# Plane loads and result stores of the mixing stage sent through GpSimd's queue

### Which function is being tuned?

```python
# x: (32, 64, 128, 128) fp32; weights: (4, 64, 64, 16, 65) real and imaginary
v = group_norm(x, 32 groups)
f = rfft2(v, norm='ortho')[:, :, :64, :]              # 64 x 65 modes
f = f.reshape(B, C, 4, 16, 65)                        # 4 heads of 16 rows
g = einsum('bihxy,hioxy->bohxy', f, w_real + 1j * w_imag)
out = x + irfft2(pad(g), s=(128, 128), norm='ortho') + bias
```

### What does the change do?

The plane loads and result stores of the mixing stage are issued by GpSimd (`pool.dma_start`) instead of SyncE (`sp.dma_start`), in the same order and behind the same waits. SyncE's and ScalarE's queues then carry only weights in this stage, once the first planes are loaded. A semaphore counts what one queue sends, so the first planes, still issued by SyncE and ScalarE, get semaphores of their own. SyncE's loads of x for the last stage (the third and fourth) get a wait for the end of the mixing.

```diff
--- before.py
+++ after.py
@@ -192,6 +192,7 @@
 
         w_loaded = [sem(f"w_loaded{s}") for s in range(2)]
         pl_loaded = [sem(f"pl_loaded{s}") for s in range(2)]
+        first_loaded = [sem(f"first_loaded{s}") for s in range(2)]
         pl_dve = sem("pl_dve")
         pl_act = sem("pl_act")
         mix_done = sem("mix_done")
@@ -322,13 +323,13 @@
             def load_planes(q, h):
 
                 src = f_dram[bass.ds(q, 1), :, :, h * KG:h * KG + KG].rearrange("q r c k g m -> (q r c) (k g m)")
-                sp.dma_start(planes[:, h].rearrange("p k g y b -> p (k g y b)"), src).then_inc(pl_loaded[h], 16)
+                sp.dma_start(planes[:, h].rearrange("p k g y b -> p (k g y b)"), src).then_inc(first_loaded[h], 16)
 
             def load_first(c, g):
 
                 src = f_dram[0, 0, c, 0:KG, g].rearrange("c k g m -> c k (g m)")
                 dst = planes[c, 0, :, g].rearrange("p k g y b -> p k (g y b)")
-                sp.dma_start(dst, src).then_inc(pl_loaded[0], 16)
+                sp.dma_start(dst, src).then_inc(first_loaded[0], 16)
 
             def load_g3(t, s):
 
@@ -336,16 +337,6 @@
                     for r in range(2):
                         src = g_dram[s, :, bass.ds(t * OQ + o, 1), r].rearrange("k o m -> k (o m)")
                         sp.dma_start(g3[r::2, s, o].rearrange("p b y -> p (b y)"), src).then_inc(g3_loaded[s], 16)
-
-            def store_g(i, m):
-                copied = (i * BODY2 + m + 1) * G_ACT
-                sp.wait_ge(g_dve, copied)
-                sp.wait_ge(g_act, copied)
-                if isinstance(i, int) and i == 0 and m < 2:
-                    sp.wait_ge(bias_added, m + 1)
-                dst = g_dram[m % 2, bass.ds((i * 2 + m // 2) * WK, WK)].rearrange("k o r m -> (k o) (r m)")
-                sp.dma_start(dst, g_st[:, m % 2].rearrange("p n y -> p (n y)")).then_inc(g_stored[m % 2], 16)
-
 
             end = NH - 1
             for j in range(BODY1 - 4):
@@ -379,9 +370,6 @@
                 elif m == BODY2 - 2:
                     load_x3(0, 0)
                     load_x3(0, 1)
-                if m % 2 and not last:
-                    load_planes(i + 1, m // 2)
-                store_g(i, m)
                 if last and m == BODY2 - 2:
                     sp.wait_ge(g_stored[0], 16 * (NQ // 2))
                     load_g3(0, 0)
@@ -410,6 +398,7 @@
                 sp.wait_ge(o_added, i * BODY3 + (j + 1) * UC3)
                 sp.dma_start(rows(out, i, j, 0, UB), x3[:, j]).then_inc(stored[j], 16)
 
+            sp.wait_ge(mix_done, NQ * GPQ)
             for j in range(2, XS3):
                 load_x3(0, j)
             sp.wait_ge(g_stored[1], 16 * (NQ // 2))
@@ -539,6 +528,35 @@
             add_dc(NH - 1, BODY1)
 
 
+            def load_planes(q, h):
+
+                src = f_dram[bass.ds(q, 1), :, :, h * KG:h * KG + KG].rearrange("q r c k g m -> (q r c) (k g m)")
+                pool.dma_start(planes[:, h].rearrange("p k g y b -> p (k g y b)"), src).then_inc(pl_loaded[h], 16)
+
+            def store_g(i, m):
+                copied = (i * BODY2 + m + 1) * G_ACT
+                pool.wait_ge(g_dve, copied)
+                pool.wait_ge(g_act, copied)
+                if isinstance(i, int) and i == 0 and m < 2:
+                    pool.wait_ge(bias_added, m + 1)
+                dst = g_dram[m % 2, bass.ds((i * 2 + m // 2) * WK, WK)].rearrange("k o r m -> (k o) (r m)")
+                pool.dma_start(dst, g_st[:, m % 2].rearrange("p n y -> p (n y)")).then_inc(g_stored[m % 2], 16)
+
+            def send(i, m, last=False):
+
+                if m % 2 and not last:
+                    pool.wait_ge(mix_done, (i * BODY2 + m + 1) * GPQ)
+                    load_planes(i + 1, m // 2)
+                store_g(i, m)
+
+            for m in range(BODY2):
+                send(0, m)
+            with pool.Fori(1, ITER2 - 1) as i:
+                for m in range(BODY2):
+                    send(i, m)
+            for m in range(BODY2):
+                send(ITER2 - 1, m, last=True)
+
             pool.wait_ge(own_max_ready, 2)
             nc.gpsimd.partition_all_reduce(all_max, own_max, P, bass.bass_isa.ReduceOp.max).then_inc(all_max_ready, 1)
 
@@ -623,7 +641,10 @@
             def build(i, s, n):
 
                 if n == 0:
-                    dve.wait_ge(pl_loaded[s], (i + 1) * 16 + (0 if s else FIRST_PARTS))
+                    if isinstance(i, int) and i == 0:
+                        dve.wait_ge(first_loaded[s], 16 if s else 16 + FIRST_PARTS)
+                    else:
+                        dve.wait_ge(pl_loaded[s], i * 16)
                 wait(dve, mix_done, (i * BODY2 + s * 2 - 1) * GPQ + n + 1)
                 y = slice(n * GK, n * GK + GK)
                 nc.vector.tensor_scalar(planes[0:C, 2, :, :, y].rearrange("p k g y b -> p (k g) (y b)"),
@@ -780,7 +801,7 @@
 
                 src = f_dram[0, 1, c, 0:KG, g].rearrange("c k g m -> c k (g m)")
                 dst = planes[C + c.start:C + c.stop, 0, :, g].rearrange("p k g y b -> p k (g y b)")
-                act.dma_start(dst, src).then_inc(pl_loaded[0], 16)
+                act.dma_start(dst, src).then_inc(first_loaded[0], 16)
 
             def free_x1(j):
                 act.wait_ge(t_done, ((NH - 1) * BODY1 + j + 1) * QUADS)
@@ -809,7 +830,10 @@
             def build(i, s, n):
 
                 if n == 0:
-                    act.wait_ge(pl_loaded[s], (i + 1) * 16 + (0 if s else FIRST_PARTS))
+                    if isinstance(i, int) and i == 0:
+                        act.wait_ge(first_loaded[s], 16 if s else 16 + FIRST_PARTS)
+                    else:
+                        act.wait_ge(pl_loaded[s], i * 16)
                 wait(act, mix_done, (i * BODY2 + s * 2 - 1) * GPQ + n + 1)
                 y = slice(n * GK, n * GK + GK)
                 nc.scalar.activation(planes[C:P, 2, :, :, y].rearrange("p k g y b -> p (k g) (y b)"),
```

### Where does the old version spend its time?

The page is one execution under the profiler, slowest core; times in us unless marked ns, Lnnn a source line. Parts: engine busy times, 40 slices in busy tenths (PEclk is TensorE's granted clock), DMA queues, the critical chain, the costliest instruction groups (busy, mean ns, idle before and its releaser), DMA issues.

```text
span 2863.8 us, 90475 instructions
## 1 busy us (share of the span) xinstructions
PE 2278.8 (80%) x39552; PEld 2178.8 (76%) x39552; DVE 1612.8 (56%) x2374; ACT 1105.2 (39%) x1169; POOL 293.9 (10%) x1435
## 2 busy tenths in 40 slices
PE   6999999999999834445545544459989898998989
PEld 6999999999999834444444444459979797887978
DVE  5555555556555334454545444437766576666767
ACT  3545555455454424334333433333323232232323
POOL 2233233233332100000000000000000000000000
PEclk9999999999999967565676667669999999999999
DMA  7767777668767888998999999889999999999998
GB/s 204 202 200 214 235 212 207 194 199 237 225 199 207 166 278 293 339 298 296 302 323 315 295 330 306 275 311 338 380 377 348 334 382 335 372 336 337 387 334 305
DMA packets 385286, 818.30 MB, mean 286 GB/s; under 512 B 9744, under 2 KB 140816, under 8 KB 370576
## 3 DMA queue, kind: packets, MB, share of 16 engines
q1 hardware_dynamic: 318608, 741.88, 77.3%
q10 hardware_dynamic: 66272, 70.29, 8.7%
HBM read 541.60 MB, written 270.53 MB: 284 GB/s over the span
## 4 chain that ended last, share of the span: by engine, by line
PE 75%; issue 12%; DMA 10%; ACT 1%; ACTq 1%; SPq 1%; DVE 0%; POOL 0%; POOLq 0%
PE ps L972 18%; PE ps L882 16%; PE ps L895 16%; PE ps L984 13%; PE ps L947 12%; DMA wring<-L_conv_weights_imag_dram 6%; DMA wring<-L_conv_weights_real_dram 1%; PE ps L906 1%; DMA f_spectrum<-arena 1%; DMA g_spectrum<-arena 1%; ACTq L783 1%; ACT arena L815 1%; DMA arena<-f_spectrum 0%; DMA wring<-in_x_dram 0%; DMA arena<-g_spectrum 0%
## 5 line engine op out<-in xcount | busy, mean ns | idle before, releaser
L947 PE MATMUL ps<-arena,wring 128*32 128x64 f32 x16640 | 435.0, 292 | 469.3 <-issue 350.5
L947 PEld LDWEIGHTS ps<-arena,wring 128*32 128x32 f32 x16640 | 409.0, 167 | 495.2 <-issue 487.6
L972 PE MATMUL ps<-tab,arena 128*64 128x128 f32 x8192 | 519.0, 280 | 73.1 <-issue 60.2
L882 PE MATMUL ps<-tab,wring 128*128 128x128 f32 x4096 | 539.5, 278 | 13.3 <-ACT arena L748 11.7
L861 ACT ACTIVATE arena<-ps,small 128x1024 f16<-128x1024 f32 x256 | 285.3, 1114 | 661.6 <-PE ps L972 661.6
L972 PEld LDWEIGHTS ps<-tab,arena 128*64 128x64 f32 x8192 | 455.3, 140 | 101.5 <-issue 75.6
L895 PE MATMUL ps<-tab,arena 128*128 128x130 f32 x4096 | 522.0, 275 | 1.3 <-issue 1.3
L759 ACT ACTIVATE arena<-ps,stat 128x390 f32<-128x390 f32 (+1 forms) x384 | 341.8, 891 | 449.7 <-PE ps L895 449.7
L703 DVE SCALAR_TENSOR_TENSOR arena<-ps,small,arena 128x1024 f16<-128x1024 f32 x256 | 328.7, 1284 | 326.4 <-ACT arena L861 326.4
L882 PEld LDWEIGHTS ps<-tab,wring 128*128 128x128 f32 x4096 | 496.8, 193 | 13.6 <-issue 13.6
L895 PEld LDWEIGHTS ps<-tab,arena 128*128 128x128 f32 x4096 | 489.7, 191 | 1.5 <-issue 1.4
(11 more groups left out here) (34 smaller groups left out, 331.0 us busy)
## 6 DMA issues: line engine op xcount, KB each, us to landing
wring<-in_x_dram SPq DMA_DIRECT2D x128, 1024.0 KB, 14.0
out_dram<-wring SPq DMA_DIRECT2D x63, 2048.0 KB, 15.8
wring<-L_conv_weights_real_dram SPq DMA_DIRECT2D x32, 2080.0 KB, 18.0
wring<-L_conv_weights_imag_dram ACTq DMA_DIRECT2D x32, 2080.0 KB, 22.0
g_spectrum<-arena SPq DMA_DIRECT2D x32, 2080.0 KB, 22.9
arena<-g_spectrum SPq DMA_DIRECT2D x128, 520.0 KB, 12.4
f_spectrum<-arena SPq DMA_DIRECT2D x30, 2080.0 KB, 13.4
arena<-f_spectrum SPq DMA_DIRECT2D x15, 4160.0 KB, 27.8
```

The costliest lines, as they stand in the source:

```text
L882: ins = nc.tensor.matmul(ps_t[n][:, c * P:c * P + P], x1[j % XR][:, 4 * n + c], dft_h, start=True, stop=True)
L947: ins = nc.tensor.matmul(ps_g[(m * GPQ + n) % 4][OH * k:OH * k + OH, y - n * GK], w_sb[:, m % 2, :, k * KY + y], planes[:, s::2 - s, k, :, ...
L972: ins = nc.tensor.matmul(ps_v[n % 2][KH * r:KH * r + KH, b, :, o], g3[:, s, o, n * CB + b, r:r + KH], table.rearrange("p (h m) -> p h m", ...
```

### How fast was the old version?

| | |
|---|---|
| time, median of 3 runs | 2864.99 us (2862.04 to 2868.56) |
| profiled execution, its time | 2865.57 us |
| its span | 2863.8 us |
| TensorE matmuls busy | 2278.8 us (80%) |
| mixing stage | about 1040 to 1887 us |
| stretch 1600 to 1860 us: TensorE busy, granted clock, DMA share, GB/s | 130.27 us, 0.68, 0.91, 303 |
| stretch 1360 to 1440 us: the same | 40.40 us, 0.65, 0.98, 314 |
| stretch 1040 to 1120 us: the same | 39.37 us, 0.69, 0.86, 291 |
| packets on the instruction queue, 1040 to 1900 us | 138, 2.26 MB |
| chain of waits, 1030 to 1900 us: TensorE, issue, imaginary weights | 38.6%, 32.3%, 19.8% |
| DMA engines around 1572 to 1578 us and 1603 to 1608 us | nearly idle (22 to 39 and 128 GB/s) |

### What happened to the run time?

The edit cost 0.74% of the run time.

The changed kernel takes 2887.05 us (median of 4 runs, 2876.96 to 2891.08) against 2864.14 us (2862.04 to 2868.56, 4 runs) for the kernel before. The ratio is 1.0074, 95% interval 1.006 to 1.0089: about 21 us slower. The profiled execution took 2876.96 us, the lowest of the four, with a span of 2875.4 us against 2863.8 us.

What follows compares the result with a forecast made beforehand. TensorE in the mixing stage was taken as held by issue gaps (339.7 us) and by data traffic (0.90 to 0.98 of DMA time). Seven plane-load tiles at 2 us more gave 2865 + 14 = 2879 us, range 2830 to 2930.

Steps and rivals of the forecast that it cites:

- Slower, by 14 us, at 2879 us: Whole kernel: 2865 + 14 = 2879 us, the loss lying in the mixing stage; chance of slower 0.50, same 0.15.
- slack: Mixing stage: plane load has two tiles against 29.4 us to landing, store about one against 24.2 us; sooner releases nothing.
- The real weights were said to land as late as the imaginary ones: Mixing stage: weights have one tile; imaginary half waited on up to 35 us after issue, real half would share that.
- TensorE's issue gaps: Mixing stage: 339.7 us idle in 106 pieces, taken for instruction fetches; instruction packets would wait behind one more stream.
- The 14 us: Mixing stage: total loss, from 2 us more in each of seven plane-load tiles.
- 2 us in each of seven tiles: Plane-load tiles of the mixing stage: 2 us more each, a quarter of the 8.2 us between the two tile kinds.
- The other side: Mixing stage: packets stop blocking SyncE's ring, DMA idle shrinks, plane-load tiles gain 4 us each, 2837 us; faster 0.35.
- idle stretches given for it: Before a tile boundary in the mixing stage: 5 us in which the DMA engines lie idle, said to shrink.

### Why was the prediction right on the time and wrong on the mechanism?

The main cause of the measured loss: the same weights take more DMA engine time. Planes and stores, sent through a third queue, are over before the weights are, so the end of each weight load, when one of the two weight streams is finished before the other, travels with nothing beside it. A 1040-byte packet of weights takes about 94 ns when its stream moves alone, and about 50 ns beside the other weight stream or beside planes. Over 28 tiles of the mixing stage, one weight stream moved alone in 80 us before and in 166 us after, while it moved beside planes or stores, with no second weight stream, in 175 us before and 6 us after. The share of weight packets above 75 ns went from 14% to 21%, and their mean from 57.8 to 60.4 ns. That is 433.0 - 414.0 = 19.0 us more engine time for weights, 6.0 us less for planes and stores, and 3.1 us more of the rest (length less DMA time), against 16.2 us more length (the remaining 0.1 us is instruction packets and rounding).

How far this is shown: that a lone stream is slow was shown with both weight halves put in one queue, which gave 94 ns for a packet and 3051.5 us, 6.3% slower, from the same bytes. That the ends left alone make the change's loss is the account of its trace, and other orders of the same transfers fit it in part. With planes and stores still in GpSimd's queue but the planes sent after the weights, there were 87 lone microseconds and the kernel took 2855.7 us, 0.44% faster than before. With the planes sent at once and the store held until the weights had landed, there were 166, and it took 2893.8 us, 1.0% slower. But with the planes alone in GpSimd's queue there were only 91, and the kernel still took 2882.4 us, 0.43% slower; that loss has another source, which was not found.

On TensorE's side the same loss is an exchange: 51.5 us more of waits for weights, 40.5 us less of issue gaps (idle time without a visible cause), and 5.4 us more of matmul time at a slightly lower granted clock (0.64 against 0.66), in a stage that ends 18.5 us later.

Point by point:

- Slower, by 14 us, at 2879 us: measured 2887 us, about 21 us by the ratio. The direction was right and the forecast was two thirds of the loss.
- Planes and stores were said to have slack, so that landing them earlier releases nothing: right as far as the traces show. They land about 10 us earlier, and the stage is no shorter.
- The real weights were said to land as late as the imaginary ones beside a plane load: right as an event (32 and 35 us after issue), and TensorE did wait more for weights, 81.0 us in place of 29.5 us. As a price it does not hold by itself. With the real weights put behind planes and store in SyncE's own queue, TensorE waited 62.6 us for them in the profile, and the kernel took 2867.8 us, ratio 0.9994: 31 us of issue gaps had gone in exchange. What the prediction lacks is the engine time of the weights, which it took as unchanged because the bytes are.
- TensorE's issue gaps, taken without proof for instruction fetches that would wait behind one more stream, were to grow: in the change this step failed. They fell from 350.5 to 310.0 us, from 3.2 to 3.0 us each. What they are was guessed rightly: 111 of 127 pauses before end within 2 us after a 16 KB instruction packet, and with both weight halves in one queue the gaps grew to 543.3 us (4.6 us each), 192.8 us more, where the stage took 185.2 us more.
- The 14 us were put together as 2 us in each of seven tiles beside which planes are loaded. Those tiles did not lengthen (415.2 us for fourteen, 418.4 before); the tiles behind them did, by 1.4 us each (379.6 against 360.2 us). And seven plane loads were counted where there are fourteen, as the stage has sixteen pairs of tiles and not eight. That the sum came near is luck: a too large price per pair (2 us against 1.2 us) met a too small count.
- The other side, in which idle time of the DMA engines before a tile's end is gained, did not come: length less DMA time was 61.5 us, 58.4 before. One of the two idle stretches given for it was none: from 1603 to 1608 us of the kernel before, the DMA engines moved 419 GB/s, and only from 1572 to 1578 us were they nearly idle (30 GB/s).

What stays open: with the stores alone in GpSimd's queue the kernel took 2915 us. Its engine time explains 30 us of the 51 us that 28 tiles lengthened, and 21 us are idle DMA time, beside imaginary weights that landed up to 43 us after issue. Why the planes and the stores moved together lose less than the stores alone was not isolated, nor why the planes alone lose. It was not shown either what makes a lone stream of small packets slow. A lone weight stream is also one that writes only half of the partitions (real weights go to partitions 0 to 63, imaginary ones to 64 to 127), and no run separates the one from the other.

### What carries over to other kernels?

Where the DMA engines are as busy as here (92 to 93% of the stage), ask first what one byte costs in engine time and beside what it travels; the waits of TensorE were exchanged for one another and did not name the cause. Let two streams of small packets start and end together, or keep large packets beside the rest of them; the second is what planes put ahead of the real weights did here, for 0.3%. A queue "of its own" for large transfers took as many turns as each weight queue here, with 16 or 32 times the bytes, so it finished first and left the small packets alone at the end. And a pause of TensorE that nothing explains may be a wait for instructions: look whether it ends behind a packet of the instruction queue.

### What did the runs show of the hardware?

- One stream of 1040-byte packets kept the 16 DMA engines fully busy at about 200 GB/s (194 GB/s with one weight queue), and two such streams reached 340 to 360 GB/s on the same engines.
- Two weight loads issued within 0.02 us of each other did not start together: 2 to 4 us after the boundary at 1647.5 us, 468 real packets and no imaginary one began, and imaginary ones followed from 4 us on. So a load can have a lone stretch at its start as well. The changed kernel, 1649.5 to 1651.5 us:

```profile
DMA packets 468, 0.49 MB, mean 243 GB/s; under 512 B 0, under 2 KB 468, under 8 KB 468
...
q1 hardware_dynamic: 468, 0.49, 105.0%
```

- TensorE's waits for weights rose from 30 to 63 us, with the real weights issued last, at no measurable cost: its issue gaps shrank by 31 us, and the DMA engines kept their share (0.92 against 0.93).
- TensorE's idle time that the profile puts down to "issue" was mostly waiting for instructions: in the mixing stage of the kernel before, 111 of 127 pauses above 0.4 us ended within 2 us after a 16 KB packet of the instruction queue. With both weight halves in one queue it grew from 350.5 to 543.3 us.
